# Eight-core transformer block on Trainium2: x transposed without its condition, and the loads, stack copies and last sums moved between queues and engines

## The chip, the cores and the metric

One Trainium2 chip runs the kernel on 8 cores. Each core takes one batch element and works alone, without exchange. A core has TensorE (PE, matrix products into PSUM; PEld is its weight loading), VectorE (DVE), ScalarE (ACT), GpSimd (POOL), and SyncE (SP), which here only issues DMAs. ACT issues DMAs on a queue of its own. The metric is the device time of the slowest core in microseconds (us). Three runs of the kernel before gave 304.42, 306.77 and 316.91 us, a median of 306.77 us.

## The reference

For each batch element x is a 512 x 512 tile. It passes four stages, cut here to what is computed:

```python
# L0: rotate groups of four columns by theta and phi
out = [x0*ct + x1*st, -x0*st + x1*ct, x2*cp + x3*sp, -x2*sp + x3*cp]
# L1: conditioned attention and feed-forward
emb = silu(sin_emb(timestep)) @ W_ada + b_ada            # 512 -> 1024
scale, shift = split(emb[:, None, :], 2)
x = ln(src) * (1.0 + scale) + shift
q, k, v = x @ Wq + bq, x @ Wk + bk, x @ Wv + bv          # 16 heads of 32
scores = where(src_mask, -inf, q @ k.T / sqrt(32) + attention_bias)
x = x + (softmax(scores) @ v) @ Wo + bo
h = ln(x) * g2 + beta2
x = x + gelu2(h @ W1 + b1) @ W2 + b2                     # 512 -> 2048 -> 512
# L2: adapter
hidden = gelu(x @ down_W.T + down_b)                     # 512 -> 128
hidden = hidden @ expert_W[id].T + expert_b[id] + domain_emb[id]
f = ln(hidden @ up_W.T + up_b + x) * gamma + beta
# L3: finite differences along rows (axis 1) and columns (axis 2)
df = -(grad(A0*f, 1) + grad(A1*f, 2)) + 0.5*(grad2(B0*f, 1) + grad2(B1*f, 2)
      + grad(grad(B2*f, 2), 1) + grad(grad(B2*f, 1), 2))
return maximum(f + df*dt, 0)
```

`ln` is a layer norm without weights; the attention bias is 16 x 512 x 512 floats (16 MB) for each core.

## The kernel before, in words

Each engine runs an instruction list written out by hand; order between engines is kept by semaphores alone. Rows are held as 4 tiles of 128 (row 4p + t lies in partition p of tile t). Products that need more than one rounded pass are made from a high part (`hi`, rounded to fp32r) and a rest (`lo`): three products hi*hi, hi*lo, lo*hi.

**Head** (`attention`, up to the first score). SP loads `columns`, x in two halves, half of W_ada, `ada_row`, the mask, Wk, Wq, Wv, five tiles of bias, the four bias and norm rows and the first quarter of W1; ACT's queue loads the other half of W_ada (`load_ada`). ACT makes sine, then silu (a table load), then the rotated halves of x (L729, L730); DVE ends the rotation (L497, L498) and takes statistics; POOL makes the inverse deviation. PE first runs 40 warm-up products (L917), then `ada_row` (L924), then W_ada against silu spread over 128 columns (L929): scale and shift come out as full rows in two PSUM banks, the same in each partition. DVE then applies both to each tile of x (L508, L510), PE transposes the tile (L826), ACT rounds it out of PSUM (L680), DVE takes the rest (L518), and PE projects the queries and keys of the first head group (L809), then the queries of the second. ACT rounds Wk, Wq (in two halves) and Wv (L737); POOL takes the rests of Wk (L437) and Wv (L439), DVE that of Wq (L535).

**Attention loop.** 64 units t (16 steps s of 4 heads): PE's scores (L848), and on even units the mask by a product (L853; POOL adds it on most odd ones, L431); DVE adds the bias and takes the maximum (L555); ACT's exponent (L697); PE turns the probabilities (L861), ACT or DVE copies them (L706, L564); PE's context (L877). From unit 8 on the three products of a head are one product over 96 rows: `stack` copies hi, hi and lo of each head between partitions by DMA, 3 copies per head, 12 for the queries and 12 for the keys of a group of four heads. All of them are issued by SP (L389), at the steps in `STACK_AT`: both groups 0 and 1 at steps 4 and 5, later groups about 4 steps ahead. PE waits for the stacks of a group at units 8, 16, 32 and 48 (`stacks_landed`); ACT waits for a group's copies before it overwrites their source (L680 of the group after). The bias has a ring of 5 steps; ACT issues the load of step s + 5 when step s is turned (L322). Between these SP loads the quarters of W1 (steps 2, 6, 11, 14), Wo (step 5) and the expert weights (step 7).

**Feed-forward, adapter and end** (`feed_forward`). W1 (L998), W2 (L1456), and then tile by tile, in the order 0, 3, 1, 2, adapter, norm and the difference fields. Outputs of tiles 0 and 3 are summed by PE in two PSUM banks (`first_out`, `last_out`, L1459). Those of tiles 1 and 2 are summed in SBUF (`centre`) by DVE (`add_columns` L1331, and for tile 1 two sums at the end of `row_fields`, L1245) and POOL (L1149, L1152, L1168). ACT takes the maximum with 0 of the four tiles in the order 1, 3, 2, 0 (L1400), and SP stores each.

## Time and profile before

| | us |
|---|---|
| median of 3 runs | 306.77 |
| the profiled execution, slowest core | 308.35 |
| its span, first to last instruction (core 7) | 306.6 |
| spans of the other cores | 297.9 to 304.6 |
| PE busy on core 7 | 283.1 (92%) |
| DVE / ACT / POOL busy | 215.1 / 148.7 / 100.5 |
| bytes moved by DMA | 49.45 MB |

All times below are from core 7 unless another is named, and count from the start of its span.
### The profile page before, as it was taken

What the parts mean: (1) busy time and instruction counts of PE and PEld (TensorE: products, weight loads), DVE (VectorE), ACT (ScalarE), POOL (GpSimd) and SP (SyncE); (2) the same over time, 40 slices, a digit from 0 to 9 for tenths busy, and PEclk for the clock granted to TensorE, in tenths of its full rate; (3) what the DMA queues carried; (4) which work ended last, traced back from release to release, by engine and by line L of the source; (5) the groups of instructions that cost most, each with busy time, mean ns of one, the idle gap of its engine ahead of it and who ended that gap; (6) DMA issues with size and microseconds to landing.
All of it is one profiled execution on the core that took longest, in us unless ns stands there. A gap on an engine that the chain in (4) does not pass through costs nothing. (4 is left out here: it accounts for less than half of the span.)

```text
span 306.6 us, 5303 instructions; the slowest of 8 cores (297.9 to 306.6 us)
## 1 busy us (share of the span) xinstructions
PE 283.1 (92%) x1941; PEld 211.3 (69%) x1941; DVE 215.1 (70%) x464; ACT 148.7 (49%) x297; POOL 100.5 (33%) x96
## 2 busy tenths in 40 slices
PE   7999999999799569998898999999999999998884
PEld 7748866667577347655566699888888777876341
DVE  3378633478376577679888872798873979796993
ACT  4744632177587527754878353566660312022113
POOL 1054798127202453215260220000000325527470
PEclk9979999999999959999999999999999999999959
DMA  7999999549999971994503003874308000110103
GB/s 142 361 287 344 316 320 214 133 108 255 293 275 297 298 231 31 315 308 118 212 0 139 2 0 73 247 291 150 137 4 306 0 0 5 32 35 1 35 0 137
DMA packets 25419, 49.45 MB, mean 161 GB/s; under 512 B 2841, under 2 KB 3365, under 8 KB 25138
## 3 DMA queue, kind: packets, MB, share of 16 engines
q1 hardware_dynamic: 19298, 36.53, 40.1%
q10 hardware_dynamic: 6096, 12.58, 14.0%
q8 instruction: 15, 0.25, 0.4%
q14 instruction: 10, 0.08, 0.1%
HBM read 41.74 MB, written 1.05 MB: 140 GB/s over the span
## 5 line engine op out<-in xcount | busy, mean ns | idle before, releaser
L555 DVE CUSTOM_DVE_ANT_0 at_probs<-shared,at_probs 128x512 f32<-128x512 f32 x64 | 44.0, 688 | 30.6 <-PE shared L853 24.5
L697 ACT ACTIVATE at_probs<-at_probs,at_neg_max 128x512 f32<-128x512 f32 x64 | 46.4, 725 | 26.9 <-DVE at_neg_max L555 26.6
L431 POOL TENSOR_TENSOR at_probs<-at_probs,at_masked_add 128x512 f32<-128x512 f32 x31 | 37.1, 1217 | 50.8 <-DMA at_probs<-in_fside_Bx16xSxS 50.8
L1456 PE MATMUL ff_acc<-weights,ff_act_hi 128*128 128x512 f32 x128 | 42.2, 411 | 0.0
L861 PE MATMUL at_ps_p<-padded,at_probs 128*128 128x128 f32 x256 | 39.5, 278 | 2.4 <-ACT at_probs_t L706 2.4
L998 PE MATMUL shared<-h_hi,weights 128*128 128x512 f32 (+1 forms) x152 | 41.0, 356 | 0.3 <-PEq L354 0.3
L861 PEld LDWEIGHTS at_ps_p<-padded,at_probs 128*128 128x128 f32 x256 | 32.3, 143 | 11.8 <-issue 6.5
L706 ACT COPY at_probs_t<-at_ps_p 128x512 f32<-128x512 f32 x48 | 27.9, 582 | 19.9 <-PE at_ps_p L861 19.6
L848 PE MATMUL shared<-at_k_stack,at_q_stack 96*128 96x512 f32 x56 | 30.0, 535 | 6.5 <-issue 6.5
L998 PEld LDWEIGHTS shared<-h_hi,weights 128*128 128x128 f32 x152 | 26.9, 188 | 4.6 <-issue 0.5
L1456 PEld LDWEIGHTS ff_acc<-weights,ff_act_hi 128*128 128x128 f32 x128 | 23.4, 188 | 6.2 <-issue 1.4
L998 PE MATMUL shared<-h_lo,weights 128*128 128x512 f32 (+1 forms) x76 | 27.0, 356 | 0.0
L1145 POOL TENSOR_TENSOR x<-x,ff_rows 128x512 f32<-128x512 f32 x4 | 6.3, 1578 | 60.6 <-PE ff_ps_t L1417 60.6
L1456 PE MATMUL ff_acc<-weights,ff_act_lo 128*128 128x512 f32 x64 | 25.3, 395 | 0.0
L809 PE MATMUL at_ps_m<-weights 128*128 128x512 f32 x84 | 25.3, 423 | 0.0
L1367 ACT ACTIVATE ff_act<-shared,columns 128x512 f32<-128x512 f32 x16 | 11.1, 691 | 19.7 <-PE shared L998 19.6
L848 PEld LDWEIGHTS shared<-at_k_stack,at_q_stack 96*128 96x128 f32 x56 | 10.8, 192 | 12.1 <-issue 10.4
L917 PE MATMUL at_ps_x<-padded 128*128 128x128 f32 x126 | 17.0, 296 | 1.6 <-POOL eps L417 1.6
L1220 DVE TENSOR_TENSOR ff_act_lo<-ff_act,ff_act_hi 128x512 fp32r<-128x512 f32 x16 | 11.0, 690 | 9.9 <-ACT ff_act_hi L1367 9.7
L917 PEld LDWEIGHTS at_ps_x<-padded 128*128 128x128 f32 x126 | 16.5, 212 | 2.1 <-POOL eps L417 1.6
L809 PE MATMUL at_ps_m<-at_wo,at_ctx_t 128*128 128x512 f32 x28 | 15.0, 617 | 2.7 <-DVE x L604 2.7
L877 PE MATMUL at_ps_x<-at_probs_t,at_v_sb 128*32 128x128 f32 x512 | 17.3, 276 | 0.0
(219 smaller groups left out, 533.1 us busy)
## 6 DMA issues: line engine op xcount, KB each, us to landing
at_probs<-in_fside_Bx16xSxS ACTq DMA_DIRECT2D x11, 1024.0 KB, 8.9
raw<-in_L_cond_W SPq DMA_DIRECT2D x6, 1024.0 KB, 8.5
at_probs<-in_fside_Bx16xSxS SPq DMA_DIRECT2D x5, 1024.0 KB, 18.6
ff_raw<-in_L_cond_W SPq DMA_DIRECT2D x2, 1024.0 KB, 6.1
at_q_stack<-at_q_hi SPq DMA_DIRECT2D x24, 64.0 KB, 6.6
at_k_stack<-at_k_hi SPq DMA_DIRECT2D x24, 64.0 KB, 7.1
at_w_ada<-in_L_cond_W_ada ACTq DMA_DIRECT2D x2, 512.0 KB, 7.4
x<-in_x SPq DMA_DIRECT2D x2, 512.0 KB, 9.2
```

Source lines behind the costliest of these rows:

```text
L431: g_.tensor_tensor(tile, tile, masked_add[:, s % T, :], ALU.add).then_inc(bias_masked, 1)
L555: v.tensor_tensor_reduce(tile, ps_s[u % SCORE_BANKS][:, :], tile, -1.0, 3.0e38, ALU.add, ALU.min, neg_max[s % 2][:, head:head + 1]).then_i ...
L697: nc.scalar.activation(tile, tile, ACT.Exp, scale=-1.0, bias=neg_max[s % 2][:, head:head + 1], accum_out=sums[s % 2][:, head:head + 1]).th ...
L706: nc.scalar.copy(probs_t[s % 2][:, head, :, :].rearrange("p t k -> p (t k)"), ps_p[u % 2][:, :]).then_inc(turned_taken[u % 2], 1)
L809: product = nc.tensor.matmul(job_bank(n)[:, :], lhs, rhs, start=(k == 0), stop=(k == len(products) - 1))
L848: product = nc.tensor.matmul(ps_s[u % SCORE_BANKS][:, :], lhs, rhs, start=(k == 0), stop=u in ON_POOL and k == len(products) - 1)
L861: last = nc.tensor.transpose(ps_p[u % 2][:, t * P:(t + 1) * P], probs[:, u % RING, t * P:(t + 1) * P], ident[:, :])
L877: last = nc.tensor.matmul(ps_ctx[s % 2][head * DH:(head + 1) * DH, :], v_sb[:, t, col:col + DH], probs_t[s % 2][:, head, t, :], start=(t = ...
L917: nc.tensor.matmul(ps_ctx[0], ident[:, :], ident[:, :], start=True, stop=True)
L998: last = nc.tensor.matmul(shared.banks[i % SCORE_BANKS][:, tokens], lhs, rhs, start=(k == 0 and tokens.start == 0), stop=(k == len(pairs) ...
L1367: nc.scalar.activation(out, ps_f[i % 3][:, :], ACT.Gelu_apprx_sigmoid, bias=columns[:, COL_B1 + i:COL_B1 + i + 1]).then_inc(gelu_made, 1)
L1456: last = nc.tensor.matmul(acc[n % 2][:, :], lhs, rhs, start=(i == 0 and k == 0), stop=(i == FT - 1 and k == 2))
```

## The change

- **Condition.** DVE no longer applies scale and shift to x. It standardises x (one TENSOR_SCALAR for each tile, L511), in the order first half, second half. PE makes the condition twice: as rows (as before, `cond_rows`) and as 8 columns (`cond_columns`: 8 products per W_ada tile with a moving operand one column wide), which ACT copies to `cond_cols`. PE transposes the standardised x after that, into four banks, one for each block of 128 features instead of each row tile; ACT applies scale and shift as it rounds a bank (L767), DVE makes the rest in two instructions (L550, L553). The residual still needs the conditioned x: DVE makes it later with two instructions for each tile (`scale_residual`, L526, L528), two tiles ahead of the first score and two in units 0 and 1; POOL's sum with the output bias waits for it, and so does PE's first turn.
- **First projections.** Keys go first, block by block as ACT and DVE deliver; Wq is rounded whole, after x; Wv is rounded by DVE (L558), not ACT; the mask is converted later.
- **Warm-up.** 24 and 0, 0, 2, 2, 4 products in place of 40 and 7, 4, 4, 4, 4.
- **Loads.** All on SP: `ada_row` first, x, W_ada, Wk, Wq, mask, Wv. Of the four rows two come early and two with Wo, the experts and the first quarter of W1, all at step 4, behind the queries' stacks of groups 0 and 1. The second quarter of W1 moves from step 6 to 8.
- **Stacks.** The keys' copies of groups 0 and 1 are issued by ACT, three behind each of the exponents 0 to 7; the queries' stay on SP.
- **Third output.** The sums of tile 1's output go to PE, into a bank freed by the feed-forward (`mid_out`): 6 products, with `half_diagonal` as the matrix for the two column fields. DVE loses both `add_columns` of that tile and the two sums L1245; POOL loses one sum (L1149).

On PE, from the program's start to the transposes (first the kernel before; `at_ps_p` are the two row banks, `at_ps_x` a scratch bank, in the change also the columns'):

```order
L917 MATMUL at_ps_x<-padded 128x128 x40
L924 MATMUL at_ps_p<-at_ada_row,at_ones 128x512 x2
L929 MATMUL at_ps_p<-at_w_ada,at_silu 128x512 x8
L917 MATMUL at_ps_x<-padded 128x128 x7
L826 MATMUL at_ps_m<-padded,x 128x128 x4
```

and in the change:

```order
L952 MATMUL at_ps_x<-padded 128x128 x24
L966 MATMUL at_ps_x<-at_ones,at_ada_row 128x1 x8
L960 MATMUL at_ps_p<-at_ada_row,at_ones 128x512 x2
L966 MATMUL at_ps_x<-at_silu,at_w_ada 128x1 x8
L960 MATMUL at_ps_p<-at_w_ada,at_silu 128x512 x2
L966 MATMUL at_ps_x<-at_silu,at_w_ada 128x1 x8
L960 MATMUL at_ps_p<-at_w_ada,at_silu 128x512 x2
```

The pair of the last two rows comes two times more. 40 one-column products have come in ahead of the transposes, and the transposes still stand behind all of the condition.

On ACT, from the first queries on (first the kernel before):

```order
L680 ACTIVATE at_q_hi<-at_ps_x,at_bq 128x512
L697 ACTIVATE at_probs,at_sums<-at_probs,at_neg_max 128x512
L680 ACTIVATE at_k_hi<-at_ps_x,columns 128x512
L697 ACTIVATE at_probs,at_sums<-at_probs,at_neg_max 128x512 x2
L706 COPY at_probs_t<-at_ps_p 128x512
```

and in the change:

```order
L708 ACTIVATE at_q_hi<-at_ps_x,at_bq 128x512
L725 ACTIVATE at_probs,at_sums<-at_probs,at_neg_max 128x512
L366 DMA at_k_stack<-at_first_k_hi 32x512
L366 DMA at_k_stack<-at_first_k_lo 32x512
L366 DMA at_k_stack<-at_first_k_hi 32x512
L708 ACTIVATE at_k_hi<-at_ps_x,columns 128x512
L725 ACTIVATE at_probs,at_sums<-at_probs,at_neg_max 128x512
```

Three DMA issues stand behind each of the first eight exponents; the 24 issues have gone from SP's list.

On DVE, ahead of the first score (the change; before, the rest of Wq, L535, was followed by the two rests of the first queries and keys, L520, at once):

```order
L556 SCALAR_TENSOR_TENSOR weights<-at_ctx_t,weights 128x2048
L558 CAST weights<-at_probs_t 128x2048
L526 TENSOR_TENSOR x<-x,at_ps_p 128x512
L528 TENSOR_TENSOR x<-x,at_ps_p 128x512
L526 TENSOR_TENSOR x<-x,at_ps_p 128x512
L528 TENSOR_TENSOR x<-x,at_ps_p 128x512
L537 SCALAR_TENSOR_TENSOR at_first_q_lo<-at_ps_m,at_bq,at_first_q_hi 128x512
L537 SCALAR_TENSOR_TENSOR at_first_k_lo<-at_ps_x,columns,at_first_k_hi 128x512
```

Five instructions have come between the rest of Wq and the rests that the first score waits for.

The diff, cut to its core:

```diff
-W1_AT, W1_LOADED = (8, 30, 43, 53), (2, 6, 11, 14)
+W1_AT, W1_LOADED = (14, 30, 43, 53), (SLOTS - 1, 8, 11, 14)
...
+KEYS_ROUNDED, QUERIES_ROUNDED = 1, 2
+WARM_UP, KEEP_WARM = (24, 0, 0, 2, 2, 4), (4, 6)
...
-        STACK_AT = {SLOTS - 1: [(g, which, heads) for g, which in ((0, 0), (0, 1), (1, 0)) for heads in (FIRST, SECOND)],
-                    SLOTS: [(1, 1, heads) for heads in (FIRST, SECOND)]}
+        STACK_AT = {SLOTS - 1: [(g, 0, heads) for g in range(2) for heads in (FIRST, SECOND)]}
...
                 sp.dma_start(shared.columns[:, :], a["columns"]).then_inc(trig_in, 16)
+                sp.dma_start(ada_row[:, :], a["L1_cond_b_ada"].rearrange("(o n) -> o n", o=1)).then_inc(row_in, 16)
                 for i in range(2):
                     sp.dma_start(x1[:, i * HX:(i + 1) * HX, :], by_rows(a["x"])[:, i * HX:(i + 1) * HX, :]).then_inc(x_in[i], 16)
-                load_ada(sp, 0)
...
+                for i in range(DT):
+                    sp.dma_start(w_ada[:, i, :], a["L1_cond_W_ada"][i * P:(i + 1) * P]).then_inc(ada_in[i], 16)
-                load_ada(sp, 2)
-                sp.dma_start(mask_in[:, :, :], by_rows(a["mask"])).then_inc(mask_landed, 16)
...
+                sp.dma_start(mask_in[:, :, :], by_rows(a["mask"])).then_inc(mask_landed, 16)
...
-                        sp.dma_start(rows[:, :, :], a["attention_rows"].partition_broadcast(P)).then_inc(rows_in, 16)
+                        sp.dma_start(rows[:, ROW_BV:ROW_BO + 1, :], a["attention_rows"][ROW_BV:ROW_BO + 1].partition_broadcast(P)).then_inc(rows_in, 16)
                     for group, which, heads in STACK_AT.get(s, []):
-                        stack(group, which, heads)
+                        stack(sp, group, which, heads)
...
-                    if s == 5:
+                    if s == SLOTS - 1:
                         sp.dma_start(wo[:, :, :], by_tiles("L1_cond_Wo")).then_inc(wo_in, 16)
-                    if s == 7:
...
+                        sp.dma_start(rows[:, ROW_G2:ROW_BETA2 + 1, :], a["attention_rows"][ROW_G2:ROW_BETA2 + 1].partition_broadcast(P)).then_inc(norm_rows_in, 16)
...
-                    pool.wait_ge(job_filled, JOB_X + t + 1)
+                    pool.wait_ge(residual_scaled, t + 1)
...
+                def standardise(i):
+                    for t in range(i * HX, (i + 1) * HX):
+                        dve.wait_ge(rstd_made, t + 1)
+                        v.tensor_scalar(x1[:, t, :], x1[:, t, :], moments[:, t, 0:1], rstd[:, t:t + 1],
+                                        ALU.subtract, ALU.mult).then_inc(x_ready, 1)
+                rotate(0)
+                take_stats(0)
+                rotate(1)
+                standardise(0)
+                take_stats(1)
+                standardise(1)
+                def scale_residual(t):
+                    if t == 0:
+                        dve.wait_ge(job_filled, JOB_X + DT)
+                        dve.wait_ge(rows_made, 1)
+                    v.tensor_tensor(x1[:, t, :], x1[:, t, :], scale_row[:, :], ALU.mult).then_inc(residual_chain, 1)
+                    dve.wait_ge(residual_chain, t + 1)
+                    v.tensor_tensor(x1[:, t, :], x1[:, t, :], shift_row[:, :], ALU.add).then_inc(residual_scaled, 1)
...
-                for j in range(T):
-                    take_rest(JOB_X + j, j + 1, columns_of(xt[1], j), columns_of(xt[0], j))
+                for t in range(DT):
+                    dve.wait_ge(rounded, t + 1)
+                    v.scalar_tensor_tensor(unshifted[:, t, :], job_bank(JOB_X + t)[:, :], cond_cols[:, t:t + 1],
+                                           xt[0][:, t, :].bitcast(F32), ALU.mult, ALU.subtract).then_inc(unshifted_made, 1)
+                    dve.wait_ge(unshifted_made, t + 1)
+                    v.tensor_scalar(xt[1][:, t, :], unshifted[:, t, :], cond_cols[:, DT + t:DT + t + 1], None, ALU.add).then_inc(job_taken, 1)
+                dve.wait_ge(weights_rounded, QUERIES_ROUNDED)
                 v.scalar_tensor_tensor(wq[1], raw_q, DH ** -0.5, wq[0].bitcast(F32), ALU.mult, ALU.subtract).then_inc(queries_split, 1)
+                v.tensor_copy(wv[0], raw_v).then_inc(values_rounded, 1)
+                for t in range(HX):
+                    scale_residual(t)
                 rest_q(0)
                 rest_k(0)
...
+                    if HX <= t + HX < T:
+                        scale_residual(t + HX)
...
+                def round_x(t):
+                    act.wait_ge(job_filled, JOB_X + t + 1)
+                    nc.scalar.activation(xt[0][:, t, :], job_bank(JOB_X + t)[:, :], ACT.Identity, scale=cond_cols[:, t:t + 1],
+                                         bias=cond_cols[:, DT + t:DT + t + 1]).then_inc(rounded, 1)
+                act.wait_ge(cond_made, 1)
+                nc.scalar.copy(cond_cols[:, :], ps_cols).then_inc(cond_taken, 1)
+                round_weights(raw_in[1], raw_k, wk)
+                for t in range(DT):
+                    round_x(t)
+                round_weights(raw_in[0], raw_q, wq, DH ** -0.5)
...
+                    if t < 2 * GH:
+                        stack(act, t // GH, 1, [t % GH])
...
+                    if u < 2:
+                        pe.wait_ge(residual_scaled, T)
...
+                def cond_columns(lhs, rhs, start=False, stop=False):
+                    for n in range(2 * DT):
+                        last = nc.tensor.matmul(ps_cols[:, n:n + 1], lhs[:, n * P:(n + 1) * P], rhs, start=start and n == 0,
+                                                stop=stop and n == 2 * DT - 1)
+                    return last
                 pe.wait_ge(ones_made, 2)
-                for c, out in enumerate((scale_row, shift_row)):
-                    nc.tensor.matmul(out[:, :], ones[:, :], ada_row[:, c * D:(c + 1) * D], start=True, stop=False)
+                cond_columns(ada_row, ones[:, 0:1], start=True)
+                cond_rows(ones[:, :], ada_row, start=True)
                 pe.wait_ge(waved, 3)
                 for t in range(DT):
                     pe.wait_ge(ada_in[t], 16)
-                    for c, out in enumerate((scale_row, shift_row)):
-                        last = nc.tensor.matmul(out[:, :], silu[:, t:t + 1].to_broadcast([P, P]), w_ada[:, t, c * D:(c + 1) * D],
-                                                start=False, stop=(t == DT - 1))
-                last.then_inc(cond_made, 1)
+                    columns = cond_columns(w_ada[:, t, :], silu[:, t:t + 1], stop=t == LAST)
...
+                    made = cond_rows(silu[:, t:t + 1].to_broadcast([P, P]), w_ada[:, t, :], stop=t == LAST)
+                made.then_inc(rows_made, 1)
                 for j in range(T):
                     keep_warm(WARM_UP[1 + j])
                     pe.wait_ge(x_ready, j + 1)
-                    turn_tile(JOB_X + j, x1[:, j, :])
+                    for t in range(DT):
+                        turned = nc.tensor.transpose(job_bank(JOB_X + t)[:, j * P:(j + 1) * P], x1[:, j, t * P:(t + 1) * P], ident[:, :])
...
                 keep_warm(WARM_UP[-1])
...
+                for which, landed in ((1, KEYS_ROUNDED), (0, QUERIES_ROUNDED)):
+                    pe.wait_ge(weights_rounded, landed)
+                    for t in range(DT):
+                        pe.wait_ge(rounded, t + 1)
+                        project(which, 0, t, t + 1)
+                    for t in range(DT):
+                        pe.wait_ge(job_taken, JOB_X + t + 1)
+                        project(which, 0, DT + t, DT + t + 1)
...
+        mid_out = acc[0]
...
-                        pool.wait_ge(centre_made, LAST)
-                        g_.tensor_tensor(centre[:, t - 1, :], centre[:, t - 1, :], dn(t - 2), ALU.add).then_inc(centre_made, 1)
...
-                        c = centre[:, t - 1, :]
-                        add(c, c, up(t)).then_inc(neighbour_chain, 1)
-                        add(c, c, last_slope).then_inc(tile_done[t - 1], 1)
...
-                        if n == LAST:
-                            add_columns(n - 1, 1, cols_added)
...
-                    add_columns(n, 0, sums)
                     if n != LAST - 1:
+                        add_columns(n, 0, sums)
...
+                add_to(mid_out, ident[:, :], dn(0), start=True)
                 pe.wait_ge(rows_made, 2 * LAST)
                 add_to(first_out, ident[:, :], up(1))
+                pe.wait_ge(centre_made, CENTRES[LAST - 1])
+                add_to(mid_out, ident[:, :], centre[:, ORDER[LAST - 1], :])
+                pe.wait_ge(diagonals_made, 5)
+                pe.wait_ge(edge_chain, 4 * LAST)
+                add_to(mid_out, half_diagonal[:, :], cols[:, 0, 2:W])
+                add_to(mid_out, half_diagonal[:, :], cols[:, 1, 0:D]).then_inc(cols_read, 1)
...
+                add_to(mid_out, ident[:, :], up(ORDER[LAST]))
                 pe.wait_ge(slope_diagonals_made, 2)
                 pe.wait_ge(row_chain, ROW_STEPS * T)
+                add_to(mid_out, ident[:, :], last_slope, stop=True).then_inc(mid_filled, 1)
...
```

## Rows read from the trace of the kernel before

**Rows 1.** Cores: span and mean granted clock.

```profile
core 1: 304.6 us, clock 0.965
core 7: 306.6 us, clock 0.971
```

**Rows 2.** Timeline, PE, head: start, duration, engine, line, out<-in, count, idle before.

```profile
1.61 11.05 PE L917 MATMUL at_ps_x<-padded 128*128 128x128 f32 x80 [1.61 <-POOL eps L417]
12.98 1.98 PE L924 MATMUL at_ps_p<-at_ada_row,at_ones 1*128 1x512 f32 x4 [0.32 <-DVE at_ada_row L486]
14.89 8.83 PE L929 MATMUL at_ps_p<-at_w_ada,at_silu 128*128 128x512 f32 x16
...
29.67 0.66 PE L826 MATMUL shared<-padded,x 128*128 128x128 f32 x4
...
39.44 0.49 PE L848 MATMUL shared<-at_first_k_hi,at_first_q_hi 32*128 32x512 f32 x1
```

**Rows 3.** Timeline, PE of core 6, the same stage.

```profile
15.71 7.13 PE L929 MATMUL at_ps_p<-at_w_ada,at_silu 128*128 128x512 f32 x16
```

**Rows 4.** Windows: PE, PEld, DVE, ACT, POOL busy (count); clock, DMA share, GB/s.

```profile
16.00:17.00 1.00, 1.00 (x3) 0.48 (x2) 0.93 (x4) 1.00 (x1) 0.44 (x2) 0.50 1.16 317
```

**Rows 5.** Timeline, weight loads (PEld) of 128 columns, head and tail.

```profile
26.79 0.42 PEld L826 LDWEIGHTS shared<-padded,x 128*128 128x128 f32 x4
...
281.94 0.97 PEld L1425 LDWEIGHTS ff_ps_d<-ff_x2t,ff_down_t 128*128 128x128 f32 x8 [0.64 <-ACT ff_x2t L1375]
```

**Rows 6.** Source line L917: ns of one, minimum/median/maximum.

```profile
L917 PEld LDWEIGHTS at_ps_x<-padded x126: 188/192/333, 1.6 to 30.8; 128*128 128x128 f32 x126
```

**Rows 7.** Timeline, DVE and ACT, head and first units.

```profile
12.51 0.41 DVE L486 TENSOR_SCALAR at_ada_row<-at_ada_row 1x512 f32<-1x512 f32 x1 [6.93 <-DMA at_ada_row<-in_L_cond_b_ada]
...
31.93 2.28 DVE L535 SCALAR_TENSOR_TENSOR weights<-at_ctx_t,weights 128x2048 fp32r<-128x2048 f32 x1
...
36.82 0.69 ACT L680 ACTIVATE at_first_k_hi<-shared,columns 128x512 fp32r<-128x512 f32 x1 [0.15 <-PE shared L809]
37.55 0.75 DVE L520 SCALAR_TENSOR_TENSOR at_first_k_lo<-shared,columns,at_first_k_hi 128x512 fp32r<-128x512 f32 x1
...
60.12 0.69 DVE L544 TENSOR_TENSOR at_v_sb<-at_ps_x,at_rows 128x512 f32<-128x512 f32 x1 [1.83 <-PE at_ps_x L809]
```

**Rows 8.** Timeline, PE and ACT, the waits at units 16, 29 and 32.

```profile
78.92 0.47 PE L848 MATMUL shared<-at_k_stack,at_q_stack 96*128 96x512 f32 x1 [2.29 <-issue]
103.99 0.69 ACT L680 ACTIVATE at_q_hi<-at_ps_m,at_bq 128x512 fp32r<-128x512 f32 x1 [3.59 <-DMA at_q_stack<-at_q_lo]
105.29 0.63 PE L861 MATMUL at_ps_p<-padded,at_probs 128*128 128x128 f32 x4 [2.11 <-ACT at_probs_t L706]
110.12 0.77 PE L848 MATMUL shared<-at_k_stack,at_q_stack 96*128 96x512 f32 x1 [4.20 <-issue]
```

**Rows 9.** Timeline, one DMA issue of SP (SPq).

```profile
53.24 0.57 SPq L389 DMA_DIRECT2D at_k_stack<-at_first_k_hi  x1
```

**Rows 10.** DMA issues by line: count, KB each, median us from issue to landing.

```profile
at_k_stack<-at_k_hi SPq DMA_DIRECT2D x24, 64.0 KB, 7.1
at_k_stack<-at_first_k_hi SPq DMA_DIRECT2D x8, 64.0 KB, 4.6
```

**Rows 11.** Windows in the loop, columns as in rows 4.

```profile
60.00:65.00 5.00, 5.00 (x26) 3.12 (x26) 2.88 (x8) 2.88 (x7) 0.00 (x0) 1.00 0.27 65
95.00:100.00 5.00, 5.00 (x29) 3.80 (x28) 2.82 (x9) 3.70 (x10) 0.00 (x0) 1.00 1.04 289
110.00:115.00 5.00, 4.88 (x26) 3.58 (x30) 3.47 (x10) 1.02 (x3) 2.28 (x2) 0.52 0.65 184
```

**Rows 12.** Timeline, DVE and PE, the end.

```profile
287.33 1.51 DVE L1331 SCALAR_TENSOR_TENSOR raw<-ff_cols,ff_half_dt,raw 128x512 f32<-128x512 f32 x1
...
297.60 1.75 DVE L1245 TENSOR_TENSOR raw<-raw,ff_by_row 128x512 f32<-128x512 f32 x1
...
301.22 1.02 PE L1459 MATMUL shared<-ff_mix_grid,ff_low 128*128 128x512 f32 x2
```

121 lines of the change are left out of this document (57 added, 64 removed).

## The prediction, made before the changed kernel had run

> **What bounds the kernel now.** I read the cores first [rows 1]: they work alone, and their spans differ by several us although they run the same instructions; the metric follows the slowest, core 7. Then the timeline of PE, stage by stage. PE is 92% busy over the span, so a stage is worth what PE waits in it or runs slower in it, and the reader should look for three things.
>
> First the head: everything up to the first score, at 39.44 us, is a chain [rows 2]. PE makes the condition until 23.7 (14.89 + 8.83), DVE applies it tile by tile, the last transposes end at 30.33 (29.67 + 0.66), and 9.1 us later the first score starts. In this stage the clock falls to its lower level, 1.2 GHz, at about 16 us [rows 4], behind a wait of 0.32 us and 1.98 us of products with a single row; the 16 passes of the condition then take 8.83 us. On core 6, which kept the upper level (2.4 GHz), they take 7.13 [rows 3]: the fall costs 1.7.
>
> Second, the stacks. PE waits 2.29 us at unit 16 and 4.20 at unit 32 for a group's copies, and 2.11 ahead of unit 32 because ACT waited 3.59 for the copies of the queries [rows 8]. The clock then stands at 0.52 for five us [rows 11]. Ahead of these waits the DMA engines are full (share 1.04 at 95 to 100 us) after standing nearly idle (0.27 at 60 to 65) [rows 11]: loads are late that could have gone earlier.
>
> Third, the end, where DVE is last: four of its instructions there belong to the third output [rows 12].
>
> **The change, part by part.**
>
> *Condition and transposes.* 24 warm-up products in place of 40 are 48 of 80 passes of 0.138 us (11.05 / 80) [rows 2]: PE is free at 1.61 + 6.6 = 8.2 us, and `ada_row`, now first after `columns`, holds it up no more. New are 5 sets of 8 one-column products, two passes each, so 80 loads of 128 columns. No row shows a load with a one-column product behind it. Eight loads under products of 128 columns take 0.97, 0.12 each; four under transposes 0.42, 0.105 each [rows 5]; if no load overlaps the next it is the 0.188 that one lasts [rows 6]. I take 0.12, the row with the same two passes: 1.9 us for a set (1.7 to 3.0). The rows of the condition stay: 1.98 for `ada_row`, 7.13 / 4 = 1.8 for a tile [rows 2, 3]. So 8.2 + 1.9 + 2.0 + 4 x (1.9 + 1.8) = 26.9; I take it that silu, now behind four rotations, and W_ada are there by 12 us. The 16 transposes (0.66 for four) take 2.6, the warm-up between them 4 x 2 x 0.138 = 1.1: they end at 30.6, against 30.33. Cover is gone here: x itself is ready much earlier, but PE comes to it only behind the condition. This part gives 0 (-1.2 with loads of 0.105, +5.4 with 0.188).
>
> *From the transposes to the first score.* DVE's list now sets it [rows 7]: the first rounding by ACT (0.69), four pairs of 0.75 and 0.41 for the rest of x (4.6), the rest of Wq (2.28), the rounding of Wv (four times 0.41: 1.6), two tiles of the residual (four sums out of PSUM, 0.69 each: 2.8), two rests (1.5). Together 13.5, some 0.5 less for the overlap of neighbours: 13.0 against 9.1, **+3.9 us**. Before, DVE applied the condition under PE's transposes, and ACT rounded Wv beside it; the residual and Wv now stand in front of the two rests that the first score needs. The bounds are 3 and 5. Units 0 and 1 take the other two residual tiles under PE's values; POOL's four sums and PE's first turn, at unit 3, come late enough to be covered.
>
> *The clock in the head.* About 5.8 us (1.9 + 2.0 + 1.9) of one-row and one-column products now stand together, against 1.98, so I expect a fall on every core, and a second one between ACT's and DVE's deliveries. I put 3.4 on it, twice the 1.7 that is in core 7's time already: **+1.7**, with -1.7 for no fall and +13 for a whole condition at half speed (the 14.8 us of the four tiles once more, less 1.7).
>
> *Loads and stacks.* An issue takes SP 0.57 us [rows 9]; 48 of them for groups 0 and 1 last 27 us, and the last group's keys land late for unit 16. With 24 on ACT both halves are issued by about unit 8. Wo, the experts and two rows (2.5 MB) leave the full stretch for the idle one, at 289 GB/s [rows 11] 8.7 us of transfer, more than the 6.3 of waits around unit 32. On rows 8 that is 2.3 + 2.1 + 4.2 = 8.6 us of waits, and 2.3 of clock behind them (4.88 busy at 0.52). I leave 0.8 for what is late next, the keys of group 2, still issued by SP at steps 9 and 10, behind a quarter of W1: **-10.1 us** on core 7 (0 to -10.9).
>
> ACT's 24 issues are 3 x 0.57 = 1.7 us in a unit. ACT is busy 2.88 of 5 us there [rows 11]; units 0 to 4 last about four us each, units 5 to 7 do not, and there it can fall up to 2 us behind. I count none, since the sequencer issues while the exponent runs; the wait that went at unit 16 would hide it.
>
> The Trainium skill speaks against this part: its page "DMA: Bandwidth & Descriptors", section "Issuing engines are not separate DMA queues", says that issuing from several engines saves only the sequencer's time, which is usually small beside the DMA itself. By that rule the move of the keys would be worth little, and the sum 2.3 us higher. The rows here say otherwise: 12 issues of a stack hold SP for 6.8 us, while a copy lands 4.6 to 7.1 us after its issue [rows 9, 10].
>
> *The end.* DVE loses 1.51 us ahead of the last field, and behind it L1245 with 1.75 and the sum after it, about 0.7 [rows 12]: 4 us less on its list. PE, which ended its sums only at 302.24 (301.22 + 1.02), gets 6 products, four of them in waits, two in the last chain, each 0.9 to 1.0 us at the upper level. Starting 1.5 us earlier with 2 us more, PE is late next, so I take **-1** (+2 if the clock is low, -3.5 if PE keeps up).
>
> *Sum.* The profiled execution took 308.35 us (span 306.6). 308.35 + 0 + 3.9 + 1.7 - 10.1 - 1 = 302.85. The median of the runs lies 1.6 below that execution: **301 us**. Core 1, at 304.6, has smaller waits to lose and would end near the same.
>
> **The rivals.**
>
> *A: the forecast*, 301 (298 to 306), chance 0.5.
>
> *B: the head costs nothing.* If a one-column set hides its loads as in the cheapest row and the clock holds, -1.2 - 1.7 in place of +1.7, the time is 297. For it: core 6 held its clock. Against: three times as many idle-like products. Chance 0.2.
>
> *C: the waits stay in the loop.* The quarters of W1, the bias and the stacks still fill the engines, or ACT's issues delay its exponents; then only some 4 of the 10 us are gained and the time is 307. For it: the share of 1.04 lasts for many us, and only 2.5 MB leave it. Against: the idle stretch is long enough for them. Chance 0.18.
>
> *D: slower.* The clock stays low through the condition, since each tile gives PE 1.9 us of loads and 1.8 of dense products in turn; +13 in place of +1.7, 312 to 314, and more if the loads take 0.188. It ends above the time before once more than about 7 us of the condition run at half speed beyond today's 3.4. For it: rows 4, where less sufficed for a fall. Against: on core 7 dense products brought it back within 4 us. Chance 0.12, three quarters of it beyond 2% slower.
>
> That x is transposed "without the condition" shortens nothing by itself is in A: the order on PE keeps it behind.
>
> **How the numbers follow.** The time is A's. 2%, about what a measurement of this kernel can tell, is 6.1 us: faster is below 300.6. A lies below that in four tenths of its cases (0.20), B in nearly all (0.19), C and D hardly: 0.40. Slower, above 312.9: D's 0.09 and a little of C: 0.10. Within 2%: 0.50. The range 295 to 311 holds A, B's middle, C and the mild half of D, and leaves out about 0.2; A's own is 298 to 306.
>
> **What would show it.** In the changed profile: transposes ending near 30 us and the first score near 43 to 45 on core 7; the pitch of the one-column loads (0.12); a granted clock of 0.50 somewhere between 11 and 20 us; DVE's residual sums straight ahead of the first two rests; no wait of PE over 1 us at units 16 and 32 and the clock at 1.00 there; a DMA share well above 0.27 some 20 us behind the first score; ACT's exponents of units 5 to 8 in step with the scores; DVE's last sum ending before PE's. The prediction is wrong if the first score comes later than 48, if the waits at the stacks are still there, or if the transposes end before 27.

## The result, and the profile of the changed kernel

The changed kernel takes 321.32 us (median of 4 runs, 319.41 to 323.72) against 306.32 for the kernel before beside it: a ratio of 1.0507, 95% interval 1.0445 to 1.0568. It is 5% slower. I had forecast 301 us, with a range of 295 to 311, and put 0.10 on slower. The ratios here leave out executions in which a die ran at a lower clock than the other, so a ratio can differ a little from that of two medians.

The profiled run took 323.72 us. Its cores, with span and mean granted clock (four of the eight):

```profile
core 0: 306.1 us, clock 0.985
core 3: 321.8 us, clock 0.942
core 4: 318.0 us, clock 0.941
core 7: 309.1 us, clock 0.975
```

Against [rows 1] the spread is new: cores 0, 1, 5 and 7 take 306 to 311 us, cores 2, 3, 4 and 6 take 318 to 322. Which cores are long changes from run to run (in another run it is core 5 alone, with 319.0), but one is enough, since the slowest sets the time.

Where the time lies, as means over the eight cores, read from PE's timelines (end of the last product on W_ada, end of the last transpose, first score, first product of the feed-forward):

| us | before | after |
|---|---|---|
| end of the condition | 23.7 | 35.7 (30.3 to 31.0 on four cores, 40.7 on four) |
| end of the transposes | 30.4 | 38.9 |
| first score | 39.5 | 52.8 (47.2 to 58.4) |
| first score to feed-forward (the loop) | 138.8 | 138.7 |
| feed-forward to the end | 123.6 | 122.9 |
| span | 301.9 | 314.4 |

All of the loss lies ahead of the first score. Between the two slowest cores, 7 before and 3 after, it is 58.3 - 39.4 = 18.9 us in the head, less 4.2 in the loop (143.2 to 139.0), and half a us more behind it: 15.2, the difference of the spans.

**The condition.** PE's timeline on core 3, as in [rows 2] (start, duration, engine, line, operation, count; L966 are the one-column products, L960 the row products, two passes each):

```profile
8.96 1.94 PE L966 MATMUL at_ps_x<-at_ones,at_ada_row 1*128 1x1 f32 x16
10.77 2.33 PE L960 MATMUL at_ps_p<-at_ada_row,at_ones 1*128 1x512 f32 x4
13.02 3.57 PE L966 MATMUL at_ps_x<-at_silu,at_w_ada 128*128 128x1 f32 x16
16.46 3.76 PE L960 MATMUL at_ps_p<-at_w_ada,at_silu 128*128 128x512 f32 x4
...
36.94 3.76 PE L960 MATMUL at_ps_p<-at_w_ada,at_silu 128*128 128x512 f32 x4
```

and on core 7:

```profile
13.43 3.21 PE L966 MATMUL at_ps_x<-at_silu,at_w_ada 128*128 128x1 f32 x16
16.50 3.76 PE L960 MATMUL at_ps_p<-at_w_ada,at_silu 128*128 128x512 f32 x4
20.05 2.15 PE L966 MATMUL at_ps_x<-at_silu,at_w_ada 128*128 128x1 f32 x16
22.06 1.96 PE L960 MATMUL at_ps_p<-at_w_ada,at_silu 128*128 128x512 f32 x4
...
27.36 1.84 PE L966 MATMUL at_ps_x<-at_silu,at_w_ada 128*128 128x1 f32 x16
29.07 1.96 PE L960 MATMUL at_ps_p<-at_w_ada,at_silu 128*128 128x512 f32 x4
```

The same instructions take 1.84 and 1.96 us at the upper level, 3.41 to 3.57 and 3.76 at the lower. Core 7 is back at the upper level at about 21 us, core 3 only when the transposes have begun. The windows of core 3 (PE's busy time and count, granted clock, DMA share, GB/s) say it without the durations:

```profile
12.00:14.00 2.00, 2.00 (x7) 0.56 1.07 299
20.00:22.00 2.00, 2.00 (x11) 0.50 1.05 351
40.00:42.00 2.00, 2.00 (x9) 0.50 1.06 345
48.00:50.00 2.00, 0.62 (x3) 0.94 0.00 0
50.00:52.00 2.00, 2.00 (x5) 0.50 0.02 4
```

The clock is at 0.50 from 12 to 42 us, and PE is busy for all of it: the profile's busy time gives no warning. On [rows 4] the same level lasted a few us. The last two rows are a second fall, behind a stretch in which PE did 0.62 us of work in 2 us. Six cores have it, among them 1 and 5, which had come back from the first; only 0 and 7 have none.

**From the transposes to the first score.** PE on core 7, which has no second fall:

```profile
39.78 0.50 PE L840 MATMUL at_ps_x<-weights 128*128 128x512 f32 x1 [0.68 <-DVE weights L553]
40.11 3.06 PE L840 MATMUL at_ps_m<-weights 128*128 128x512 f32 x12
43.01 3.80 PE L840 MATMUL at_ps_x<-weights 128*128 128x512 f32 x16
47.17 0.46 PE L879 MATMUL shared<-at_first_k_hi,at_first_q_hi 32*128 32x512 f32 x1 [0.36 <-DVE at_first_k_lo L537]
```

The twelve products of 3.06 us on core 1, in its second fall:

```profile
39.45 4.50 PE L840 MATMUL at_ps_m<-weights 128*128 128x512 f32 x12
```

The four feature banks come ready together, behind the last tile, so ACT's four roundings and DVE's four pairs follow each other while PE waits for each (0.68); 28 more products, 6.7 us, stand behind the last pair, because the queries' products are placed behind the last of the keys' and the second group's queries ahead of the first score. DVE's own list ended only 0.36 us later.

**The loop.** What stood at unit 32 on [rows 8] is still there on seven cores, smaller (1.0 to 3.5 us, against 2.8 to 4.4 on all eight before), and a new wait has come at the seventh turn. ACT and PE on core 3 (ACTq are DMA issues in ACT's list; L734 is the copy of turned probabilities):

```profile
83.73 0.60 PE L894 MATMUL at_ps_p<-padded,at_probs 128*128 128x128 f32 x4
83.57 0.60 ACTq L366 DMA_DIRECT2D at_k_stack<-at_k_hi  x1
84.21 1.47 ACTq L324 DMA_DIRECT2D at_probs<-in_fside_Bx16xSxS  x1
85.72 0.59 ACT L734 COPY at_probs_t<-at_ps_p 128x512 f32<-128x512 f32 x1 [2.11 <-issue]
86.45 0.63 PE L894 MATMUL at_ps_p<-padded,at_probs 128*128 128x128 f32 x4 [1.89 <-ACT at_probs_t L734]
```

ACT idles 2.11 us in front of a copy whose input is ready from 84.33 on (83.73 + 0.60), because its sequencer is issuing the stacks and one load of the bias until 85.68; PE waits 1.89 for the copy (1.1 to 2.9 on the eight cores).

### The profile page after: what moved, and what is told of

It is laid out like the page before. It is cut to its first block and busy times, and to the rows that moved or that the text cites. A ratio compares the mean times of both kernels' runs of the same rounds, so it can differ in the third digit from the quotient of the medians.

```text
span 321.8 us, 5371 instructions; the slowest of 8 cores (306.1 to 321.8 us)
## 1 busy us (share of the span) xinstructions
PE 302.4 (94%) x1971; PEld 224.3 (70%) x1971; DVE 215.2 (67%) x470; ACT 147.0 (46%) x296; POOL 98.4 (31%) x95
## 3 DMA queue, kind: packets, MB, share of 16 engines
q10 hardware_dynamic: 6960, 13.11, 14.2%
HBM read 41.74 MB, written 1.05 MB: 133 GB/s over the span
## 5 line engine op out<-in xcount | busy, mean ns | idle before, releaser
L580 DVE CUSTOM_DVE_ANT_0 at_probs<-shared,at_probs 128x512 f32<-128x512 f32 x64 | 43.7, 686 | 29.8 <-PE shared L884 23.1
L1504 PE MATMUL ff_acc<-weights,ff_act_hi 128*128 128x512 f32 x128 | 42.2, 410 | 0.0
L894 PE MATMUL at_ps_p<-padded,at_probs 128*128 128x128 f32 x256 | 38.6, 273 | 3.1 <-ACT at_probs_t L734 3.1
L894 PEld LDWEIGHTS at_ps_p<-padded,at_probs 128*128 128x128 f32 x256 | 31.5, 141 | 12.3 <-issue 5.9
L734 ACT COPY at_probs_t<-at_ps_p 128x512 f32<-128x512 f32 x48 | 27.9, 581 | 20.2 <-PE at_ps_p L894 17.8
L879 PE MATMUL shared<-at_k_stack,at_q_stack 96*128 96x512 f32 x56 | 29.3, 523 | 2.7 <-issue 2.5
L840 PE MATMUL at_ps_m<-weights 128*128 128x512 f32 x84 | 26.1, 439 | 0.0
L840 PE MATMUL at_ps_x<-weights 128*128 128x512 f32 x60 | 16.7, 413 | 1.8 <-DVE weights L553 1.4
L840 PEld LDWEIGHTS at_ps_m<-weights 128*128 128x128 f32 x84 | 15.9, 206 | 3.4 <-issue 1.0
L1274 DVE TENSOR_TENSOR ff_act_lo<-ff_act,ff_act_hi 128x512 fp32r<-128x512 f32 x16 | 11.0, 690 | 10.8 <-ACT ff_act_hi L1412 10.7
L550 DVE SCALAR_TENSOR_TENSOR at_rot<-at_ps_m,at_cond_cols,weights 128x512 f32<-128x512 f32 x1 | 0.8, 753 | 25.0 <-ACT weights L767 25.0
```

Of the source, the lines that this page charges most:

```text
L580: v.tensor_tensor_reduce(tile, ps_s[u % SCORE_BANKS][:, :], tile, -1.0, 3.0e38, ALU.add, ALU.min, neg_max[s % 2][:, head:head + 1]).then_i ...
L734: nc.scalar.copy(probs_t[s % 2][:, head, :, :].rearrange("p t k -> p (t k)"), ps_p[u % 2][:, :]).then_inc(turned_taken[u % 2], 1)
L840: product = nc.tensor.matmul(job_bank(n)[:, :], lhs, rhs, start=(k == 0), stop=(k == len(products) - 1))
L879: product = nc.tensor.matmul(ps_s[u % SCORE_BANKS][:, :], lhs, rhs, start=(k == 0), stop=u in ON_POOL and k == len(products) - 1)
L894: last = nc.tensor.transpose(ps_p[u % 2][:, t * P:(t + 1) * P], probs[:, u % RING, t * P:(t + 1) * P], ident[:, :])
L1504: last = nc.tensor.matmul(acc[n % 2][:, :], lhs, rhs, start=(i == 0 and k == 0), stop=(i == FT - 1 and k == 2))
```

## The experiments

Each ratio is to the kernel before, run beside it on the same chip. There were four such chips, on which the kernel before took 311.65, 308.71, 308.12 and 313.44 us; between chips only ratios and stages are compared. The changed kernel was not run beside these, so the microseconds that an expectation names are judged by their ratio to 306.

### The one-column products made wider

```diff
-        ps_cols = ps_x[1][:, 0:2 * DT]
+        WIDE = 512 // (2 * DT)
+        ps_cols = ps_x[1][:, :].rearrange("p (n c) -> p n c", c=WIDE)
...
-                    columns = cond_columns(w_ada[:, t, :], silu[:, t:t + 1], stop=t == LAST)
+                    columns = cond_columns(w_ada[:, t, :], silu[:, t:t + 1].to_broadcast([P, WIDE]), stop=t == LAST)
```

> The changed kernel with each one-column product of the condition widened to 64 columns: the same 40 products and the same weight loads, but 64 columns behind each load in place of one. Theory (the clock): what made the head long is that PE falls to its lower clock in the row and one-column products at 12 to 14 us and on five cores stays there to the end of the condition. With wider products it keeps or regains the upper level: the transposes begin at 27 to 28 us on all cores (they began at 30.2 to 30.9 on the three cores that recovered and at 40.5 on the five that did not), the first score comes at about 44 in place of 47 to 58, and the time is about 307, 14 less than the changed kernel's 321.3. Rival (the loads): the 80 loads and the work behind the transposes are what costs; the clock falls all the same, some cores again start the transposes at 40, and the time stays at 318 to 323.

Measured: 319.15 us, ratio 1.018 (1.004 to 1.033). The expectation counts five slow cores in the changed kernel's profile; there are four. PE on core 4 of this run:

```profile
13.14 3.61 PE L967 MATMUL at_ps_x<-at_silu,at_w_ada 128*128 128x64 f32 x16
16.54 3.69 PE L961 MATMUL at_ps_p<-at_w_ada,at_silu 128*128 128x512 f32 x4
20.06 1.91 PE L967 MATMUL at_ps_x<-at_silu,at_w_ada 128*128 128x64 f32 x16
...
28.81 1.94 PE L961 MATMUL at_ps_p<-at_w_ada,at_silu 128*128 128x512 f32 x4
```

A set of eight takes 1.89 to 1.91 us at the upper level, against 1.84 with one column: the columns don't set it. All eight cores now come back at 19 to 22 us and end the condition at 30.2 to 31.5; none ends it at 40.7. The two runs that follow, on the same chip and with one-column products, have four and three cores at 40.7.

That this is no chance shows in the moment of the first fall. In the three traces with one-column products, the changed kernel's and those two, the granted clock over 11 to 15 us is 0.69 to 0.88 on the 13 cores that came back by 21 us (they fell at 12.5 to 14.1 us), and 0.59 to 0.67 or 0.92 to 0.94 on the 11 that stayed low (they fell before 12.4 or behind 14.3). With 64 columns, in the one trace of this run, cores 0 and 7 fell at 11.5 and 12.2 us and came back all the same. Core 3 of the changed kernel, whose clock over 20 to 22 us was still 0.50, and core 7 of this run:

```profile
12.00:13.00 1.00, 1.00 (x2) 0.62 1.14 324
...
12.00:13.00 1.00, 1.00 (x2) 0.62 1.04 311
20.00:22.00 2.00, 2.00 (x15) 1.00 1.00 296
```

So it is the one-column products that hold the clock down over the whole condition, on the cores whose fall comes early or late; why the moment matters, no run shows. I was wrong in part: the first fall, at 11.5 to 14.2 us, stays, the condition ends at 31 and not at 27, and the first score comes at 47.4 to 49.6, not 44. The latest first score of the eight cores was 58.4 in the changed kernel and is 49.6 here, so the held clock is some 9 us of it. In time the theory missed: 307 us would have been a ratio of 1.00, and 1.018 lies between it and the rival's 1.04 to 1.05.

### Without the one-column products on W_ada

```diff
                 for t in range(DT):
                     pe.wait_ge(ada_in[t], 16)
-                    columns = cond_columns(w_ada[:, t, :], silu[:, t:t + 1], stop=t == LAST)
...
                     made = cond_rows(silu[:, t:t + 1].to_broadcast([P, P]), w_ada[:, t, :], stop=t == LAST)
```

> The changed kernel without the 32 one-column products on W_ada (only the eight on the row of biases remain, so the columns that x is scaled with are not the condition's; part of the computation is left out). Theory (the clock): the 32 products cost 6.8 us at the upper level and 13.6 at the lower, and it is they that hold the clock down; without them the condition ends at 20 to 22 us on all cores, the first score comes at 36 to 38, and the time is about 301 to 302. Rival (the rows alone): the clock falls in the row products of the bias as well and stays low in the four tiles; then the condition ends at 27 to 28, the first score comes at 44, and the time is 307 to 308.

Measured: 309.69 us, ratio 0.991 (0.987 to 0.996), for a kernel that leaves out the condition's share of the columns. On core 3 the sixteen row passes follow each other:

```profile
13.16 8.83 PE L960 MATMUL at_ps_p<-at_w_ada,at_silu 128*128 128x512 f32 x16
```

8.83 is the duration of [rows 2]: the fall of the kernel before, no more. The condition ends at 21.5 to 23.1 on all cores, the first score comes at 38.3 to 39.9 (expected 36 to 38), and of the 5% nothing is left. The 32 products, with the clock that they hold down, are the loss. That the first score is no earlier than before, although the transposes end at 24.5 to 26.3 against 28.3 to 33.3, shows what the second half of the head costs: 12.8 to 14.2 us here, 9.1 before.

### DVE's list ahead of the first score

```diff
-                dve.wait_ge(raw_in[2], 16)
-                v.tensor_copy(wv[0], raw_v).then_inc(values_rounded, 1)
-                for t in range(HX):
-                    scale_residual(t)
                 rest_q(0)
                 rest_k(0)
+                dve.wait_ge(raw_in[2], 16)
+                v.tensor_copy(wv[0], raw_v).then_inc(values_rounded, 1)
+                for t in range(HX):
+                    scale_residual(t)
```

> The changed kernel with the two rests of the first queries and keys moved on DVE's list ahead of the rounding of Wv and the two residual tiles (four sums). The prediction's step: these six instructions stand in front of the first score and cost it about 4 us; then the first score comes 4 us earlier on every core and the time is about 317.5. Rival: PE's last products for the first queries wait for the rest of Wq, and ACT must round both before DVE can take their rests, so DVE does the six instructions mostly while it would wait; then the first score comes 1 to 1.5 us earlier, DVE is late in units 0 to 3 instead, and the time is 320 to 321.

Measured: 327.24 us, ratio 1.044 (1.030 to 1.057). From the last transpose to the first score it is 13.9 us on the mean of the cores, as in the changed kernel (13.9). On core 4 the rest of the first keys is done at 45.37, yet PE begins the score at 46.50, when its own products end:

```profile
44.62 0.75 DVE L537 SCALAR_TENSOR_TENSOR at_first_k_lo<-at_ps_x,columns,at_first_k_hi 128x512 fp32r<-128x512 f32 x1
...
42.78 3.79 PE L840 MATMUL at_ps_x<-weights 128*128 128x512 f32 x16
46.50 0.50 PE L879 MATMUL shared<-at_first_k_hi,at_first_q_hi 32*128 32x512 f32 x1
```

On the two cores that came back from the first fall and have no second one (1 and 4) the stretch is 13.0 to 13.1 us, against 13.5 on the two such cores of the changed kernel. The rival holds, and by less than it said: the five instructions (the expectation counts six) cost some 0.4 us, and DVE's list, on which I had built this term, did not set the first score.

### Weights done before the condition is awaited

```diff
+                round_weights(raw_in[1], raw_k, wk)
+                round_weights(raw_in[0], raw_q, wq, DH ** -0.5)
                 act.wait_ge(cond_made, 1)
                 nc.scalar.copy(cond_cols[:, :], ps_cols).then_inc(cond_taken, 1)
-                round_weights(raw_in[1], raw_k, wk)
...
-                round_weights(raw_in[0], raw_q, wq, DH ** -0.5)
```

On DVE the rest of Wq and the rounding of Wv stand ahead of the rests of x, the residual behind those of the first queries and keys.

> The changed kernel with the weights done before the condition is awaited: ACT rounds Wk and Wq ahead of its wait for the condition's columns (it idles there from 15.5 to 29 us on core 0), DVE makes the rest of Wq and rounds Wv ahead of the rests of x, and the residual comes behind the rests of the first queries and keys. Theory: ACT's and DVE's idle time before the transposes hides the 2.3, 1.9 and 1.2 us of these, the stretch from the first projection to the first score falls from 13 us to 8.5, and the time from 321.3 to about 317. Rival: the four feature banks come ready together, behind the last tile, and the four roundings of ACT and four pairs of DVE in a row (6 us) then set the first score with PE's last products behind them; the stretch falls by 2 us or less and the time is 319 to 321.

Measured: 323.50 us, ratio 1.033 (1.019 to 1.047). The stretch behind the transposes is 12.8 us on the mean, 1.1 less: the rival again, for the stretch. Three cores ended the condition at 40.7.

### Loads and stacks alone, on the kernel before

The diff ahead of the prediction, its lines on W1, `STACK_AT`, the rows, Wo and the experts, and ACT's three issues behind each of the first eight exponents; head and end as in the kernel before.

> The kernel before with only the loads and stacks of the change: keys' copies of groups 0 and 1 issued by ACT, Wo, experts, two rows and the first quarter of W1 at step 4, the second quarter at step 8. The prediction's step: the waits of PE at units 16 and 32 and the clock behind them go, the loop from the first score to the feed-forward (138.8 us on the mean of the eight cores) shortens by 4 us on the mean and 10 on the slowest core, and the time falls by 2 to 3%. Rival: ACT falls behind at units 5 to 8, where its issues for the keys and one bias load stand ahead of a copy that PE waits for (1.1 to 2.9 us at the seventh turn in the changed kernel), and what was late at unit 32 is late elsewhere; the loop stays within 1 us of 138.8 on the mean and the time within 1% of the kernel before.

Measured: 306.62 us, ratio 0.997 (0.990 to 1.003). The loop is 137.6 us on the mean, 1.2 less than 138.8; unit 32 still waits 1.4 to 3.0 us on seven cores, and all eight have a new wait of 1.1 to 1.3 at the seventh turn. The rival holds, though the loop fell by a little more than the 1 us it allowed. In the other run of loads, all stacks are left on SP (the difference to the run above):

```diff
-        STACK_AT = {SLOTS - 1: [(g, 0, heads) for g in range(2) for heads in (FIRST, SECOND)]}
+        STACK_AT = {SLOTS - 1: [(g, which, heads) for g, which in ((0, 0), (0, 1), (1, 0)) for heads in (FIRST, SECOND)],
+                    SLOTS: [(1, 1, heads) for heads in (FIRST, SECOND)]}
...
-                    if t < 2 * GH:
-                        stack(act, t // GH, 1, [t % GH])
```

> The kernel before with the loads of the change (Wo, experts, two rows, two quarters of W1 at their new steps), but all stack copies issued by SP as before. If ACT's issues are what takes the gain away, the wait of 1.1 to 2.9 us at the seventh turn is absent here, the wait at unit 32 is at 1 to 2 us as in the changed kernel, and the loop is 136 to 137.5 us on the mean, 0.5 to 1% faster than the kernel before. If the keys' copies on SP come late behind the queries', PE waits 2 us or more at unit 16 and the time is that of the run with the keys on ACT or worse.

Measured: 322.53 us, ratio 1.037 (1.028 to 1.046). The seventh turn has no wait, as expected, but PE waits 11.2 to 14.7 us at unit 16 and the loop is 150.9. SP (SPq are its issues) and PE on core 0:

```profile
60.90 0.54 SPq L406 DMA_DIRECT2D at_wo<-in_L_cond_Wo  x1
62.03 0.65 SPq L408 DMA_DIRECT2D experts<-in_experts_t  x1
63.33 0.51 SPq L366 DMA_DIRECT2D at_k_stack<-at_k_hi  x1
...
86.38 0.76 PE L851 MATMUL shared<-at_k_stack,at_q_stack 96*128 96x512 f32 x1 [11.30 <-issue]
```

The keys of group 1 stand behind the loads that were moved to step 4, and are not there until 86. So the early loads can be had only with these copies out of SP's list, and then ACT pays for them, or ahead of the loads in it, as in the next run. The page "DMA: Bandwidth & Descriptors" of the Trainium skill, section "Issuing engines are not separate DMA queues", counts as gain of a second engine only the sequencer's time. The measurement here differs from it: the gain is the place in the list, 13.3 us of loop between the two runs (150.9 to 137.6), and it is spent on repairing what the earlier loads break.

### Keys of group 0 on ACT, of group 1 on SP

```diff
-        STACK_AT = {SLOTS - 1: [(g, 0, heads) for g in range(2) for heads in (FIRST, SECOND)]}
+        STACK_AT = {SLOTS - 1: [(g, which, heads) for g, which in ((0, 0), (1, 0), (1, 1)) for heads in (FIRST, SECOND)]}
...
-                    if t < 2 * GH:
-                        stack(act, t // GH, 1, [t % GH])
+                    if t < GH:
+                        stack(act, 0, 1, [t])
```

> The kernel before with the loads of the change and the keys' copies of group 0 on ACT, of group 1 on SP. It stands between two runs: all keys on ACT (0.997 of the kernel before, with waits of 1.1 to 1.3 us at the seventh turn) and all on SP (1.037, with a wait of 11 to 15 us at unit 8). Theory: the wait at unit 8 came from group 0's keys alone, 24 issues back in SP's list; without it and without the wait at the seventh turn the ratio is 0.99 to 0.995. Rival: SP's list is too long either way and PE waits at unit 16 for 2 us or more: ratio 1.0 or above.

Measured: 312.81 us over all runs, ratio 1.001 (0.998 to 1.005), where the theory had 0.99 to 0.995. The expectation has the wait of the run before at unit 8; it was at unit 16. Neither unit 16 nor the seventh turn waits now, but unit 32 does, 2.2 to 4.8 us, and the loop is 139.1. What one place gives, the next takes.

### The third output alone

The functions of the end, from the changed kernel, on the kernel before.

> The kernel before with only the third output on TensorE. The prediction's step: 1 us less at the end (DVE's and ACT's work behind PE's last product falls from 4.4 to 6.8 us to 4.2; PE ends its sums up to 1 us later). Expected a ratio of 0.995 to 1.0. Rival: PE's six products lengthen its list by as much as DVE saves, and the ratio is 1.0 to 1.005.

Measured: 307.83 us over all runs, ratio 0.997 (0.992 to 1.002). From the feed-forward to the end it is 122.6 to 122.8 us on six cores and 124.5 to 124.7 on two, against 123.6 on the mean of the kernel before: 0.9 less on six, 0.9 more on two, 0.4 less on the mean. In time that is too little to be told from no change.

### Rows turned into columns

```diff
-                    columns = cond_columns(w_ada[:, t, :], silu[:, t:t + 1], stop=t == LAST)
...
+                pe.wait_ge(row_copied, 2)
+                cond_columns(ada_row, ones[:, 0:1], start=True, stop=True).then_inc(cond_made, 1)
...
+                act.wait_ge(rows_made, 1)
+                nc.scalar.copy(ada_row[:, 0:D], scale_row[0:1, :]).then_inc(row_copied, 1)
...
+                v.tensor_copy(ada_row[:, D:2 * D], shift_row[0:1, :]).then_inc(row_copied, 1)
```

> The changed kernel with another way to the condition's columns: scale and shift are made only as rows, all four tiles of x are transposed without the condition, and then the first row of each is copied out of PSUM (ACT one, DVE the other) and turned into eight columns by eight products on one partition; 36 warm-up products ahead of the bias row in place of 24. ACT rounds Wk and Wq, and DVE makes the rest of Wq, while they are idle; ACT rounds Wv; PE makes the first projections in the order in which their inputs come (all products on the rounded x before those on its rest). Theory (32 one-column products, and the clock that they hold down, are what made the head long, and PE's products behind DVE's last rest the rest of it): the condition ends at 21 to 22 us, the transposes at 24 to 25, the first score comes at 34 to 37 on all cores, and the time is 1 to 2% below the kernel before. Rival (the four banks that come ready together set the first score, whatever PE does): the first score comes 13 us behind the transposes, at 38 to 39, and the time is that of the kernel before.

Measured: 306.82 us, ratio 0.996 (0.993 to 1.000). PE ends the condition at 20.4 to 21.4 us and the transposes at 22.2 to 23.2, with the clock at 1.00; this is the transpose without the condition for the price that I had hoped for. But the first score comes at 39.8 to 42.2. Two things stand in between. One is the clock again: behind the eight products that turn the row PE waits for ACT, 1.81 us on core 4, and on all eight cores the clock falls at 25 to 27 us, to 34 on core 4:

```profile
28.00:30.00 2.00, 2.00 (x5) 0.50 0.85 237
```

The other is DVE. DVE and GpSimd (POOL) on core 4:

```profile
26.04 3.51 DVE L553 SCALAR_TENSOR_TENSOR weights<-at_ctx_t,weights 128x2048 fp32r<-128x2048 f32 x1 [3.60 <-ACT weights L765]
...
31.43 4.26 DVE L559 TENSOR_SCALAR weights<-at_rot,at_cond_cols 128x512 fp32r<-128x512 f32 x1
...
22.83 4.57 POOL L440 TENSOR_TENSOR weights<-at_probs_t,weights 128x2048 fp32r<-128x2048 f32 x1 [1.56 <-ACT weights L765]
...
30.76 4.64 POOL L442 TENSOR_TENSOR weights<-at_probs_t,weights 128x2048 fp32r<-128x2048 f32 x1 [3.36 <-ACT weights L782]
```

A DVE instruction of 0.49 us lasts 4.26 and ends at 35.69, 0.29 behind the end of GpSimd's sum (35.40); one of 2.28 lasts 3.51 and ends at 29.55, 2.15 behind the end (27.40) of the other. Both look as if DVE had begun when GpSimd was done, as far as GpSimd's ends can be trusted, which are rough in the profile.

### GpSimd kept idle beside DVE's rests

```diff
-                pool.wait_ge(weights_rounded, KEYS_ROUNDED)
-                g_.tensor_tensor(wk[1], raw_k, wk[0].bitcast(F32), ALU.subtract).then_inc(keys_split, 1)
                 pool.wait_ge(values_rounded, 1)
+                pool.wait_ge(job_taken, JOB_X + DT)
...
+                dve.wait_ge(weights_rounded, KEYS_ROUNDED)
+                v.tensor_tensor(wk[1], raw_k, wk[0].bitcast(F32), ALU.subtract).then_inc(keys_split, 1)
                 dve.wait_ge(weights_rounded, QUERIES_ROUNDED)
```

> The run with the rows turned into columns, with GpSimd kept idle while DVE makes the rests: DVE makes the rest of Wk too (2.3 us, in a stretch in which it was idle), and GpSimd's rest of Wv waits until DVE has taken the last rest of x. In the run before it, one DVE instruction of 0.49 us lasted 4.26, to 0.3 us behind the end of a sum on GpSimd of 4.64, and one of 2.28 lasted 3.51, to 2.2 us behind the end of another. Theory: the two engines exclude each other there, and that cost 5 us of the stretch in front of the first score; then no such DVE instruction lasts over 2.5 us, the first score comes at 36 to 37 in place of 39.8 to 42.2, and the time is 4 to 5 us (1.5%) lower than that run's, 1.5 to 2% below the kernel before. Rival: those durations are DVE waiting for something else (PSUM, the stream of loads at a DMA share of 1); they stay and the first score stays at 40 to 42.

Measured, on core 4:

```profile
24.69 2.29 DVE L554 SCALAR_TENSOR_TENSOR weights<-at_ctx_t,weights 128x2048 fp32r<-128x2048 f32 x1 [1.27 <-ACT weights L766]
...
28.86 0.48 DVE L560 TENSOR_SCALAR weights<-at_rot,at_cond_cols 128x512 fp32r<-128x512 f32 x1
...
37.52 0.50 PE L886 MATMUL shared<-at_first_k_hi,at_first_q_hi 32*128 32x512 f32 x1
```

The theory of the two engines holds: all such instructions are back at 0.49 and 2.28, and the first score comes at 37.1 to 38.9, 3.5 us earlier on the mean (37.8 against 41.3), a little less than expected. The Trainium skill says it in its page "SBUF — State Buffer", section "Who interferes with whom": a DVE instruction with two inputs in SBUF contends with one of GpSimd that reads SBUF, and one that runs in a two-port mode locks the shared pair of ports, whichever of the two engines issues first blocking the other for its whole length. The traces agree on both, the 2.28 and the 0.49 us; in which mode the second ran they don't show.

What is left of the stretch is PE's own. From its first projection to the first score PE works 10.8 to 11.9 us on the eight cores with 0.4 us of pauses at most, and 3 to 7 us of that at the lower level. Core 4, which has no pause from 25.67 to 37.52:

```profile
28.00:30.00 2.00, 2.00 (x6) 0.50 0.72 141
```

The time of this run, 317.69 us, tells nothing of that: in all four runs of this kernel most cores, in the profiled one all eight, ran the loop at a lower clock.

```profile
42.00:44.00 2.00, 2.00 (x8) 0.81 1.05 315
100.00:110.00 10.00, 10.00 (x86) 0.81 0.66 211
210.00:220.00 10.00, 10.00 (x45) 1.00 0.55 190
```

On this core, 4, it stood at 0.81 from 38 us, just behind the first score, to 198, and the loop took 150 to 152 us on all eight. The same happened in each run of the kernel with the keys divided as well:

> The run with GpSimd kept idle, and with the keys' copies of group 1 issued by SP behind the queries', those of group 0 alone by ACT. Theory: the wait of 1.0 to 2.5 us at the seventh turn is ACT's issues for group 1 and one bias load in front of a copy; with them on SP it is under 0.5, group 1's keys land by unit 12 and PE does not wait at unit 16, and the loop is 1 to 2 us shorter than with all keys on ACT. Rival: the issues on SP make Wo, the experts and W1 7 us later and the wait at unit 32 grows by what the seventh turn loses; the loop stays the same.

Measured: 317.48 us, ratio 1.033 (1.022 to 1.044), with the loop at 150 to 152 us on six cores; on the two at the upper level (0 and 1) it is 141.8 and 137.4, with waits of 3.00 and 3.75 us at unit 32 and none at the seventh turn, which speaks for the rival. Why these two kernels meet the lower clock every time, and others now and then, stays open.

### The changed kernel without its head

The end and the loads and stacks of the change on the head of the kernel before: the two parts of the runs above together.

> The changed kernel with the condition and the first projections as in the kernel before: its loads and stacks in the loop and its third output on TensorE stay, its head (the condition as columns, the transposes without it, the order of the head's loads and the warm-up) is undone. Theory: the whole loss of 15 us is the head's, and the other parts are worth what they measured alone, 0.3% each; the first score comes at 37 to 42, the loop is 137 to 139 on the mean, and the ratio to the kernel before is 0.99 to 0.995. Rival: the two gains are not added, since the slowest core is set by falls of the clock in the loop that neither part touches; the ratio is 0.996 to 1.0.

Measured: 312.02 us against 313.44, ratio 1.000 (0.994 to 1.006). The rival holds: the two small gains don't add up to one that can be seen. So the head is the whole loss of 5%, and the other parts together are worth nothing that this measurement can show.

## Why the prediction was wrong, point by point

**The cost of a set of one-column products was right.** I took 1.9 us; at the upper level they last 1.84 to 1.94. The bounds (1.7 to 3.0) were not needed.

**The clock in the head was the step that failed.** I put +1.7 us on it, with +13 as a bound, and gave the bound, as rival D, a chance of 0.12 in all. It is what happened on four cores of eight. At the upper level throughout, the condition would end at about 27.5 us (31.0 less 3.5, the excess of the first two sets and the first rows on core 7); on the slow cores it ends 13.2 later. D's price was near: it took 14.8 us for a condition at the lower level throughout, less the 1.7 of core 7. Its chance was not. Two errors led there. I read from [rows 4] that a fall comes and from core 7 of the kernel before that dense products bring the clock back within 4 us; but there sixteen row passes stood together, and in the change no more than four do before the next set of one-column products. And I judged by a core, where the time is set by the slowest of eight: a fall that stays on half of the cores is in nearly every run.

There was a slip in the sum as well. The 30.6 us for the transposes were worked out at the upper level [rows 3] and compared with 30.33 of core 7, which has a fall of 1.7 in it. The two falls that I expected, one in the condition and one behind the transposes, 3.4 together, belonged in the sum whole. Then the first score comes at 30.6 + 13.0 + 3.4 = 47.0 us, and on the four cores that recovered it came at 47.2 to 47.6. For those cores the mechanism was right and the size near; the second fall came too, on six cores of eight.

**From the transposes to the first score** I forecast 13.0 us, and it is 13.5 to 14.6. The size was right and the reason wrong. I added up DVE's list; moving five instructions of it gained some 0.4 us on cores without a second fall, and nothing on the mean. By the timelines it is the shape of the banks (all four ready at once), PE's products placed behind the last of DVE's pairs, and on six cores a second fall of the clock while PE waits (12 products of 3.06 us take 4.05 to 4.51); no run changed the banks alone. With the products in the order in which their inputs come and GpSimd out of DVE's way it is still 15 us, for the condition itself comes earlier: the products that turn the row (1.94), the rounding of Wq, whose load lands at 23 to 25 us and which ends 0.1 to 1.9 us behind those products, and then PE's own 10.8 to 11.9 us, in part at the lower level.

**The loop was the second term that failed:** -10.1 us forecast on core 7, -4.2 between the slowest cores, -0.1 on the mean. On core 7 of the kernel before the loop took 143.2 us, on the others 137.0 to 139.8: I took the waits of the worst core of one execution for those of the kernel. In other runs the slowest core of that kernel is any of the eight. In the profiled one no other core had a wait of more than 1.23 us to lose at unit 16. Of the 2.0 us that unit 32 lost on the mean (3.5 to 1.5), 1.6 came back at the seventh turn, where I had seen that ACT "can fall up to 2 us behind" and counted none, since the sequencer would issue while the exponent runs. It does; but the copy behind the issues waits for them.

**The end** was right on the mean and not on the core that sets the time: -1 forecast, -0.7 measured on the mean, but +0.5 on core 3 (124.5 us, where the seven others have 122.6 to 122.8). Done alone it was -0.4 on the mean. The bound of +2 was for a low clock; core 3 ran all of this at 1.00, and what it has beyond the others is a wait of PE of 1.43 us for DVE (L1300), 59 us into the feed-forward.

**The rivals were not exclusive.** I had worked out each rival with all the other terms of the forecast in it: D with the loop's -10, C with the mild clock. Their conditions lie in different stages, and both came. D's clock beside C's loop gives 308.35 + 0 + 3.9 + 13 - 4 - 1 = 320 us for the profiled execution, which took 323.7; the slip of 1.7 is half of the rest. By the chances that I gave them, and taken as independent, the two together had 0.02. The sum was the right one to make; the range left its worst corner out.

## What to carry to other kernels

Before narrow products are added to a tuned stretch, ask what the clock does through the whole of it, and read that from the granted clock, not from PE's busy time: 30 us at 100% busy ran at half speed, and columns made from the finished row by eight products in place of 40 cost 1.94 us, though the clock fell for 3 to 7 us behind these too. A wait read on the slowest core of one execution is not the kernel's: compare all cores, and take the wait that each of them has. And a load can't be made earlier in a list without making later what stands behind it, so look first at what is queued there.

## What was not expected of the hardware

- With one-column and row products in turn, the clock stayed at its lower level for 31 us on some cores of the changed kernel and came back after 7 us on others, with the same instructions and the first set on W_ada begun within 0.5 us (13.00 to 13.43). Which of the two it was went with the moment of the fall, without exception on 24 cores in three traces. With 64 columns in place of one it came back on all eight.
- DVE and GpSimd exclude each other for whole instructions: 0.49 us became 4.26, 2.28 became 3.51, and both went back when GpSimd was kept idle.
- A kernel whose first score came 3.5 us earlier ran its loop at a clock of 0.81, in each of its four runs, on six or all eight cores. No run here shows why.
